# A graph-attention and mixture-of-experts kernel: another order of VectorE's work in a step, the block tables inside the last step, and one-column exp and SiLU calls on ScalarE

## The diff under test

VectorE's calls in a step stand in another order, and the choice of the experts is cut into six pieces (`choose`), which stand between other groups' work. The statistics of the first layer norm (`stats1_of`) stand after the placing, and the low part of the transposed tokens (`split_x`) after the choice. The split of the shared weights is done one step earlier (i = -1). The block tables are cut into seven pieces that stand between the `hidden` and `hid_low` calls of the last step with a group Z. The padding is stored in step NG+1, and the waits for the last output stores of part A stand in part B, on GpSimd. ScalarE calls a SiLU on one column after the attention's exp, and an exp on one column after the fourth SiLU.

```diff
         add_after = keep("add_after", [P, NB], I32)
+        x2 = keep("x2", [P, 4, GT, D])
         s_loaded = sem("s_loaded")
+        stored = (sem("stored_even"), sem("stored_odd"))
...
                 if inside(i - 3, NG):
                     sp.wait_ge(S["out_ready"], (i - 2) * 2)
-                    sp.dma_start(one(out_g, i - 3), x2[:, (slot + 1) % 4]).then_inc(S["stored"][1 - par], 32)
+                    sp.dma_start(one(out_g, i - 3), x2[:, (slot + 1) % 4]).then_inc(stored[1 - par], 32)
                 if isinstance(i, int) and i == 3:
                     sp.wait_ge(S["s_split"], 3)
                     for e in range(E):
                         sp.dma_start(up_raw[:, e * WC:(e + 1) * WC], experts[:, e, 0:WC]).then_inc(up_loaded[e], 16)
-                if isinstance(i, int) and i == NG:
+                if isinstance(i, int) and i == NG + 1:
                     sp.wait_ge(S["pad_ready"], 1)
                     for e in range(E):
...
             rounds(sp, body)
             sp.wait_ge(S["padded"], 16 * (E + 2))
-            for par in range(2):
-                sp.wait_ge(S["stored"][par], through(NG - 2 + par, par, 16))
...
+            act.wait_ge(S["a_const"], 1)
             def body(i, slot):
                 par = slot % 2
                 U, X, Y, V, Q, F = i + 3, i + 2, i + 1, i, i - 1, i - 2
                 hasU, hasX, hasY, hasV, hasQ, hasF = (inside(g, NG) for g in (U, X, Y, V, Q, F))
-                if isinstance(i, int) and i == 0:
+                if isinstance(i, int) and i == -1:
                     act.wait_ge(s_loaded, 16)
                     for m in range(3):
...
                     act.activation(probs[:], centred[:], ACT.Exp).then_inc(S["exp_ready"], 1)
+                if hasF:
+                    act.activation(spare[:, 0:1], ident[:, 0:1], ACT.Silu)
                 if hasX:
                     keep_wh(X, par, 1)
...
                     silu(F, 3)
+                    if inside(i + 1, NG):
+                        act.activation(spare[:, 1:2], ident[:, 0:1], ACT.Exp)
                 if hasU:
                     keep_xnT(U, 1 - par, 1)
...
+            def stats1_of(U, par):
+                cs = Chain(dve, S["c_stats1"], U * GT)
+                wait_if(dve, S["mv1_ready"], U)
+                dve.wait_ge(S["a_xin"][par], through(U, par, 16))
+                for t in range(GT):
+                    cs.step(dve.bn_stats(stats1[:, t], x_sb[:, par, t]))
+                cs.wait()
+                wait_if(dve, S["ln1_ready"], U - 1)
+                hold(dve, S["dve_held"])
+                for t in range(GT):
+                    last = dve.bn_aggr(mv1[:, par, t], stats1[:, t])
+                last.then_inc(S["mv1_ready"], 1)
...
+            def choose(Z, n):
...
+                if n == 0:
                     dve.wait_ge(S["logits_ready"], Z + 1)
                     ch.step(dve.tensor_copy(stash[:, ST_L:ST_L + GT * E], E_L))
+                    return
+                ch.wait()
+                if n == 1:
                     ch.step(dve.tensor_tensor(ge[:], other, own, ALU.is_ge))
                     ch.step(dve.tensor_tensor(gt[:], other, own, ALU.is_gt))
                     ch.step(dve.tensor_reduce(logit_max[:], L, AX.X, ALU.max))
+                elif n == 2:
                     ch.step(dve.tensor_tensor(ge[:], ge[:], lower_e[:].unsqueeze(1).to_broadcast([P, GT, E, E]), ALU.mult))
+                elif n == 3:
                     ch.step(dve.tensor_tensor(gt[:], gt[:], ge[:], ALU.max))
...
+                elif n == 4:
                     ch.step(dve.tensor_reduce(rank[:], gt[:], AX.X, ALU.add))
+                else:
                     dve.tensor_scalar(chosen[:], R, 2.0, None, ALU.is_lt).then_inc(S["chosen_ready"], 1)
...
+            def split_shared(m):
+                dve.wait_ge(S["s_hi_ready"], m + 1)
+                dve.tensor_tensor(s_lo[:, m], s_raw[:, m], s_hi[:, m].bitcast(F32), ALU.subtract).then_inc(S["s_split"], 1)
...
+            def block_tables(n):
+                if n == 0:
+                    do(dve.tensor_tensor(count[:], free_row[:], exp_base[:], ALU.subtract))
+                    dve.tensor_copy(pad_row[:], free_row[:]).then_inc(S["pad_ready"], 1)
+                    do(dve.tensor_scalar(count_i[:], count[:], float(BT - 1), None, ALU.add))
...
-                if isinstance(i, int) and i == 0:
-                    split_shared()
+                last_step = isinstance(i, int) and Z == NG - 1
                 if hasY:
                     scores(Y, 1 - par)
+                    softmax_step(Y, 1)
                 if hasZ:
-                    split_x(Z, par)
+                    choose(Z, 0)
                 if hasY:
-                    softmax_step(Y, 1)
+                    softmax_step(Y, 2)
+                if hasZ:
+                    choose(Z, 1)
                 if hasV:
                     relu(V, par, 0)
                 if hasY:
-                    softmax_step(Y, 2)
+                    softmax_step(Y, 3)
+                if hasZ:
+                    choose(Z, 2)
+                if hasR:
+                    out_half(R, (slot + 1) % 4, 0)
+                if hasY:
+                    softmax_step(Y, 4)
                 if hasV:
                     x2_half(V, slot, 0)
-                if hasY:
-                    softmax_step(Y, 3)
-                if hasU or hasZ:
-                    stats_and_choice(U, Z, 1 - par, hasU, hasZ)
-                if hasY:
-                    softmax_step(Y, 4)
-                if hasR:
-                    out_half(R, (slot + 1) % 4, 0)
+                if hasZ:
+                    choose(Z, 3)
                 if hasV:
                     relu(V, par, 1)
+                if hasZ:
+                    choose(Z, 4)
+                if hasV:
                     x2_half(V, slot, 1)
                 if hasZ:
-                    place(Z, par, zslot, 0)
+                    choose(Z, 5)
+                    split_x(Z, par)
                 if hasR:
                     out_half(R, (slot + 1) % 4, 1)
                 if hasZ:
+                    place(Z, par, zslot, 0)
                     place(Z, par, zslot, 1)
-                if hasY:
-                    softmax_out(Y)
-                if hasZ:
                     place(Z, par, zslot, 2)
                     place(Z, par, zslot, 3)
                     place(Z, par, zslot, 4)
+                if hasU:
+                    stats1_of(U, 1 - par)
+                if hasY:
+                    softmax_out(Y)
+                if isinstance(i, int) and i == -1:
+                    for m in range(3):
+                        split_shared(m)
+                if hasZ:
                     hidden(Z, 0)
+                if last_step:
+                    block_tables(0)
                 if hasV:
                     stats2_of(V, par, slot)
                 if hasZ:
                     hid_low(Z, 0)
+                if last_step:
+                    block_tables(1)
+                if hasZ:
                     hidden(Z, 1)
+                if last_step:
+                    block_tables(2)
+                if hasZ:
                     hid_low(Z, 1)
+                if last_step:
+                    block_tables(3)
+                if hasZ:
                     hidden(Z, 2)
+                if last_step:
+                    block_tables(4)
+                if hasZ:
                     hid_low(Z, 2)
+                if last_step:
+                    block_tables(5)
                 if hasX:
                     diag(X, par)
                 if hasZ:
                     hidden(Z, 3)
                     hid_low(Z, 3)
+                if last_step:
+                    block_tables(6)
             rounds(dve, body)
...
             split_down(0)
+            for par in range(2):
+                pool.wait_ge(stored[par], through(NG - 2 + par, par, 16))
             for j in range(-1, 4):
                 body(j, j % 8)
```

More of the change, by code:

```diff
@@ L119, in part_a @@
         v[k] for k in ("experts", "shared", "s_raw", "s_loaded", "up_raw", "up_loaded", "w_first", "w_first_loaded"))
-    H, KH, out, regions = v["H"], v["KH"], v["out"], v["regions"]
+    H, KH, out, regions, x2, stored = (v[k] for k in ("H", "KH", "out", "regions", "x2", "stored"))
     WX = D + 2
@@ L187, in part_a @@
         relu_x = sb("relu_x", [P, 2, 2 * D])
-        x2 = sb("x2", [P, 4, GT, D])
         xn2 = sb("xn2", [P, 4, GT, DX])
@@ L218, in part_a @@
         gate = sb("gate", [P, 2, TG])
+        spare = sb("spare", [P, 2])
         hidT = sb("hidT", [P, 2, TG])
@@ L246, in part_a @@
         S = {n: sem(n) for n in names.split()}
-        for n in "a_xin a_again a_adjin stored scattered".split():
+        for n in "a_xin a_again a_adjin scattered".split():
             S[n] = [sem(n + "_even"), sem(n + "_odd")]
@@ L717, in softmax_out @@
                 last.then_inc(S["probs_ready"], 1)
[L719 to L731, removed]
-                if hasZ:
```

(84 more changed lines are left out.)

## The program it belongs to

```python
def gat(h, adj, W, a):
    Wh = h @ W
    e = leaky_relu((Wh @ a[:F])[:, :, None] + (Wh @ a[F:])[:, None, :], 0.2)
    attention = softmax(where(adj == 0, -1e9, e), axis=2)
    return elu(attention @ Wh)

def ffn(x, gate_w, w1, w2, sg_gate, sg_up, sg_down):
    topk_w, idx = top_k(x @ gate_w.T, 2)
    comb = scatter(softmax(topk_w), idx)
    routed = sum_e comb[:, e] * (silu(x @ w1[e].T) @ w2[e].T)
    shared = (silu(x @ sg_gate.T) * (x @ sg_up.T)) @ sg_down.T
    return routed + shared

x = x + gat(layernorm(x), adj, W, a)
x = x + ffn(layernorm(x), ...)
```

## The kernel as it stood

| | |
|---|---|
| time, median of 3 runs (lowest, highest) | 1070.5 us (1069.16, 1072.08) |
| the profiled execution, its own time | 1066.63 us |
| its span in the profile | 1064.9 us |
| TensorE matmul busy | 914.3 us, 86% |
| VectorE busy | 649.5 us, 61% |
| ScalarE busy | 543.6 us, 51% |
| GpSimd busy | 474.8 us, 45% |

### One profiled run, no edit

How to read it: one execution, slowest core, us unless ns; L and a number is a source line. 1 busy time by engine, 2 the same in 40 slices (tenths; PEclk the granted TensorE clock), 3 DMA queues, 4 the chain that set the end, 5 groups by cost and what they waited for, 6 DMA issues and landing times. The chain is left out here.

```text
span 1064.9 us, 21583 instructions
## 1 busy us (share of the span) xinstructions
PE 914.3 (86%) x6348; PEld 842.4 (79%) x6349; DVE 649.5 (61%) x1471; ACT 543.6 (51%) x926; POOL 474.8 (45%) x472
## 2 busy tenths in 40 slices
PE   3569888898789888998888189999999999999994
PEld 2348777687668777787777189999999999999994
DVE  2666566646564665656545379766666666666662
ACT  3466444644365444643443056666665666656661
POOL 2125423443244334443433169755454554545554
PEclk9899989988899898998999689999999999999998
DMA  6122622232223221121111563755555454554543
GB/s 215 58 68 86 223 101 71 82 106 72 69 70 105 72 82 61 62 81 48 60 66 52 152 209 61 115 91 96 84 92 88 82 95 84 94 87 81 95 64 40
DMA packets 85480, 96.41 MB, mean 91 GB/s; under 512 B 15280, under 2 KB 79024, under 8 KB 85296
## 3 DMA queue, kind: packets, MB, share of 16 engines
q1 hardware_dynamic: 58832, 59.74, 18.9%
q0 software_dynamic: 26592, 36.00, 18.7%
HBM read 48.63 MB, written 47.07 MB: 90 GB/s over the span
## 5 line engine op out<-in xcount | busy, mean ns | idle before, releaser
L1102 POOL DMA_INDIRECT out_rows<-y_sb,rows x142 | 226.0, 1592 | 187.6 <-DVE y_sb L1203 134.8
L375 POOL DMA_INDIRECT regions<-xn,scatter_row x128 | 131.5, 1028 | 190.9 <-DVEq L45 150.0
L1134 ACT ACTIVATE hid<-ps_H 128x512 f32<-128x512 f32 x142 | 85.0, 598 | 162.6 <-PE ps_H L1231 159.7
L1253 PE MATMUL ps_Y<-w_hi,hT_hi 128*128 x568 | 164.7, 290 | 1.8 <-DVE y_sb L1203 1.8
L1231 PE MATMUL ps_H<-xT_hi,up_hi 128*128 128x256 f32 x568 | 159.7, 281 | 3.0 <-DVE xT_lo L1188 3.0
L1171 DVE TENSOR_TENSOR hT_lo<-hid,hT_hi 128x512 fp32r<-128x512 f32 x142 | 109.0, 767 | 83.9 <-ACT hT_hi L1141 83.7
L1231 PE MATMUL ps_H<-xT_hi,up_lo 128*128 128x256 f32 x568 | 159.3, 280 | 0.0
L1231 PE MATMUL ps_H<-xT_lo,up_hi 128*128 128x256 f32 x568 | 159.0, 280 | 0.0
L1253 PE MATMUL ps_Y<-w_hi,hT_lo 128*128 x568 | 158.7, 279 | 0.0
L1253 PE MATMUL ps_Y<-w_lo,hT_hi 128*128 x568 | 158.7, 279 | 0.0
L589 PE MATMUL ps_D<-s_hi,hidT_h 128*128 128x256 f32 x256 | 90.3, 353 | 60.3 <-DVE x L825 54.7
(11 more groups left out here) (172 smaller groups left out, 2098.8 us busy)
## 6 DMA issues: line engine op xcount, KB each, us to landing
rows<-regions SPq DMA_DIRECT2D x71, 265.0 KB
x_sb<-in_x SPq DMA_DIRECT2D x16, 512.0 KB
x_again<-in_x SPq DMA_DIRECT2D x16, 512.0 KB
out_rows<-x SPq DMA_DIRECT2D x16, 512.0 KB
up_raw<-in_experts SPq DMA_DIRECT2D x8, 512.0 KB, 9.6
w_lo<-in_experts SPq DMA_DIRECT2D x7, 512.0 KB, 6.9
regions<-zero_rows SPq DMA_DIRECT2D x9, 265.0 KB, 3.7
out_rows<-y_sb,rows POOLq DMA_INDIRECT x142
```

What stands on the lines that cost most here:

```text
L375: pool.indirect_dma_start(out=regions, out_offset=bass.IndirectOffsetOnAxis(ap=scatter_row[:, par, c:c + 1], axis=0), in_=xn2[:, slot, c % ...
L1102: pool.indirect_dma_start(out=out, out_offset=bass.IndirectOffsetOnAxis(ap=rows[:, slot, t, D + E:DX].bitcast(U32), axis=0), in_=y_sb[:, s ...
L1134: act.activation(hid[:, ks], ps_H[:, ks], ACT.Silu).then_inc(S["silu_ready"], 1)
L1253: last = pe.matmul(ps_Y[:, t, 0:D], lhs[:, 1 - par, k, t * P:(t + 1) * P], rhs[:, bass.ds(base + k * D, D)], start=(n == 0), stop=(n == 3 ...
```

## Measured

Run time went down by 5.8%.

| | before | after |
|---|---|---|
| time, median of 4 runs (lowest, highest) | 1069.8 us (1067.1, 1072.1) | 1010.0 us (1002.3, 1020.5) |
| ratio, 95% interval | | 0.942 [0.936, 0.948] |
| span of the profiled execution | 1064.9 us | 1018.7 us |
| a step of part A, typical distance of two output stores | 34.2 us | 30.5 us |
| TensorE idle between the parts | 22.0 us | 6.1 us |

The change takes 60 us, 5.8%; 85 us were forecast. The profiled execution after is the slowest of its four runs (1020.5 us), 1.8% above the fastest, and the ratio leaves it out (median of the other three: 1008.1 us).

The account below looks back on a forecast made before the run. TensorE was taken to bound part A, waiting once each full step for VectorE's addition. 69 us (13 steps at 5.3) + 10 between the parts + 6 for split and tail = 85 us, so 1070.5 - 85 = 985 us, range 966 to 1012.

Parts of the forecast that it names:

- Main cause: Part A's full steps: TensorE's 4.0 us wait for VectorE's addition of the down product's first half goes, addition about 4 us earlier.
- The clock: Down product's second half in part A: the low clock after the wait costs some 2 us more a step, which leaves.
- a rival in which the low clock stays and only moves: TensorE in part A: the low clock stays and only moves, 26 us are lost, end near 1010 us; no chance given.
- the size of the gain per step: Full steps of part A: 5.3 us less a step, 13 times, 69 us.
- The cost that was counted: Ahead of the first `hidden`: TensorE's next up product waits for the attention's normalisation, about 1.3 us.
- The table loads: ScalarE: two 1.28 us loads move into idle time; the one before SiLU gives 0.3 to 1 us, mostly offsetting the normalisation.
- Between the parts: TensorE's 22.0 us idle: tables move into the last step, delaying `hidden` 3 to 4 us; stores waited for later; 10 us net.
- The first steps and the tail: Earlier split of the shared weights and the tail's steps, where the same wait is shorter: about 6 us gained.

## Looking back

### Why the prediction was right in its direction and too high in its size

The forecast was 985 us. The measured 1010 us lie inside its range of 966 to 1012 us, at the upper edge; the gain is 60 us, not 85. Some 48 us of it come from 13 shorter steps and some 10 us from the idle time between the parts.

**Main cause, as forecast.** The kernel is faster because VectorE now adds the first half of the down product before the choice of experts, instead of behind it. Before, TensorE waited 4.0 us a step for that addition and then ran its next 24 products in 5.3 us; after, it does not wait, and they take 3.0 us. The addition starts 1.3 us after the end of the first half's products, where it started 5.6 us after it, so it came 4.3 us earlier; about 4 were forecast. A step fell from 34.2 to 30.5 us. Moved alone in the old kernel, this one call gives 997.0 us against 1068.6, at least as much as the whole change. Put back in the changed kernel, it makes a step 34.2 us again and the time 1053.5 us.

**The clock, as forecast.** Before, the products after the wait took 0.41 us each where others took 0.28. From 128 to 520 us the granted clock was 0.91 before; from 123 to 431 us it is 0.99 after. Of TensorE's two levels, 2.4 and 1.2 GHz, the lower one is all but gone from the steady steps: their longest wait, 4.0 us, fell to 1.2 us. The 2 us that the prediction took for it are 2.3 us (5.3 - 3.0). The prediction had a rival in which the low clock stays and only moves, and which ends near 1010 us. The time came out there, but not for that reason: the clock of 0.99 rules it out.

**The step that failed: the size of the gain per step.** It was put at 5.3 us and is 3.7 us, about 20 us over 13 steps. The sum had no term for a collision between VectorE and GpSimd. In the new order GpSimd's cast of `xT_h` (1.05 us) falls on VectorE's fourth `hidT_l`, which then takes 2.14 us instead of 0.69, and the next down product waits 1.2 us for it. With the cast moved within GpSimd's queue, and nothing else changed, the instruction is back at 0.69 us, a step at 29.0 us and the time at 991.0 us, 19 us less. That is the missing term.

The two come together because of the new order, not because the step is shorter: with the addition put back in the changed kernel a step takes 34.2 us, as before, and the cast falls on `hidT_l` in 15 of its 16 calls; with the addition alone moved in the old kernel a step takes 28.6 us, and it does so in 5; in the old kernel itself it does so in 2. By the traces it is the statistics of the first layer norm, now behind the placing, that move the cast: GpSimd needs them ahead of its scatters, and its first scatter starts 2.0 us after VectorE's first `hidT` of the step, where it started 0.3 us ahead of it. No run moved the statistics alone.

Without the collision the forecast of 5.3 us a step is met to 0.1 us (34.2 - 29.0 = 5.2). That it is so close is partly luck, as the low clock gave 0.3 us more than was counted and the table loads, counted as 0.3 to 1 us, gave nothing.

The Trainium skill, "SBUF — State Buffer", section "Who interferes with whom", says that a VectorE instruction with two inputs in SBUF contends with a GpSimd instruction that reads SBUF. The traces agree: `hidT_l` reads two tiles in SBUF and grew; `hidT`, with one input from PSUM, kept its 0.69 us where it overlapped the cast, as in nine steps of the kernel with the addition alone moved.

**The cost that was counted.** The attention's normalisation ahead of the first `hidden` was to cost 1.3 us a step. From 100 to 520 us TensorE waits there 10 times in the changed kernel, 9.4 us in all and 1.2 us at most, and 12 times with the cast moved, 10.1 us in all. Where only the addition was moved, this wait comes once, with 0.2 us. It is more than the 0.4 us that the rest of the new order costs net: 29.0 us a step with the cast moved, against 28.6 us in the old kernel with the addition moved.

**The table loads.** They were to give 0.3 to 1 us near TensorE's path. They give nothing. In the new order both loads are hidden without the calls, the one ahead of exp by VectorE's work in front of `relu_x`, the one ahead of SiLU by the normalisation in front of `hidden`. The exp call pushes `hidT_h`, and with it `hidT_l`, 0.18 us later, by the traces just into the cast. Without the two calls a step takes 29.9 us instead of 30.5, and the time is 1003.0 us; the steps show this cost, while the intervals of the two times overlap.

The Trainium skill, "ScalarE: Activation LUTs", section "What ACT_TABLE_LOAD costs", gives about 1283 ns for the load and 1380 ns of drain for each switch. The trace has the 1.28 us of the load. It does not show the drain: in the kernel without the calls there are 1.31 us in all from the end of `hidT_h` at 319.78 to the start of the exp at 321.09.

**Between the parts.** 10 us net were forecast, with 3 to 4 us lost in the last step. TensorE's idle time fell from 22.0 to 6.1 us, and the last step grew by 6 us: about 10 us net. Counted from the first `hidden`, the fourth came 3.5 us later, as forecast, but the last addition 6 us; that the net is met is partly luck, as the idle time gave 16 us where 13 to 14 would have made the 10. With the old end of part A put back the changed kernel takes 1020.7 us, 11 us more.

**The first steps and the tail.** Some 6 us were counted for the earlier split of the shared weights and for the tail. They are all but missing. With the shared weights split at the old step the time is 1007.9 us, with an interval that overlaps the changed kernel's. In that kernel's profile the whole stretch from the first output store to the last group's first `hidden` is 49 us shorter than before, of which 13 steps at 3.7 us make 48, so the tail gives about 1 us. In the changed kernel's profiled run the first output store even comes 6 us later, at a clock of 0.83 from 60 to 110 us; the runs differ among themselves there, and why stays open.

### What to carry to other kernels

When the engine that bounds a kernel waits once a step, look in the other engine's queue for the one instruction it waits for and move that alone first: here one call moved gave 72 us, and the rest of the new order gave some of that back (28.6 us a step became 30.5). Another order on one engine also moves the others' work against it: here statistics that VectorE computes later delayed GpSimd's scatters and the cast behind them. So check, in the new alignment, which VectorE instructions run beside a GpSimd instruction that reads SBUF, those with two SBUF inputs first of all, and move the one that nobody waits for. A table load is worth moving only where its function is what the next engine waits for last; here two one-column calls that moved loads off a path they were not on cost 0.6 us a step.

### What the hardware showed unexpectedly

- A VectorE instruction that GpSimd's cast stretches ends a fixed time after the cast, whichever of the two is recorded to start first. In the changed kernel `hidT_l` starts at 328.22, 0.53 us ahead of the cast (328.75 to 329.80), takes 2.14 us and ends at 330.36. In the kernel with only the addition moved, `hidT_l` starts at 389.59, 0.56 us after the cast (389.03 to 390.09), takes 1.06 us and ends at 390.65. Both end 0.56 us after the cast, and so, to 0.01 us, do all 14 that it stretches in the changed kernel. Without the one-column calls `mask`, with one SBUF input, starts at 320.42, 0.15 us ahead of the cast (320.57 to 321.62), takes 1.35 us instead of 0.28 and ends 0.15 us after it. The cast keeps its length, 1.04 to 1.05 us in all 16 of its calls in the changed kernel.
- So the growth of `hidT_l` (1.45 us) exceeds the cast's whole length: the 0.53 us that it was on ahead of the cast count for nothing. The Trainium skill, "SBUF — State Buffer", section "Who interferes with whom", says that the order of issue decides which of the two blocks. By the recorded starts it was the cast that held in both orders; as the profile's spans on GpSimd are rough, which of the two was issued first stays open.
- What the collision costs hangs on the instruction that it falls on. On `hidT_l` it stops the down product at once; on `mask` it appears as a longer wait for `relu_x` (1.68 instead of 0.78 us). That is 30.5 against 29.9 us a step, and by the traces a delay of 0.18 us on ScalarE parts the two cases.
